# Retention and a quantised FFN on eight cores: a first chunk normalised by two engines, parameters ahead of k, earlier weight casts, attention weights cast DRAM to DRAM in chunks 2 and 3

## The chip, the cores and the metric

The kernel runs on one Trainium2 chip, on 8 of its cores at once. Each core takes 4 of the 32 sequences and works without the others; all weights are given to every core. The metric is the device time of the slowest core in microseconds (us). Engines are named as the profile names them: PE is TensorE's matmuls (PEld its weight loads), DVE is VectorE, ACT is ScalarE, POOL is GpSimd, SP is SyncE.

## The reference

A layer norm without weights, and two branches on the normalised rows that are added to x: retention (attention with a decay in place of the softmax, H = 16 heads of 64) with a group norm over each head, and an FFN whose weights are int32 and are scaled by 1/127.

```
x = x + attn(layernorm(x)) + ffn(layernorm(x))          # x: 32 sequences of 2048 tokens, C = 1024
attn: q, k, v = xn @ wq.T, xn @ wk.T, xn @ wv.T          # weights f32, 1024 x 1024
      scores = (q k^T) * gamma_h ** (i - j)  for i >= j, else 0
      y = scores @ v;  y = (y - mean) * rsqrt(var + 1e-5) * gn_w + gn_b   # over time and head width
      return y @ wo.T
ffn:  h = silu(xn @ (wg/127).T) * (xn @ (wu/127).T)      # 3072 wide
      return h @ (wd/127).T
```

## The kernel before, in words

**Tiling.** The code is written engine by engine, with semaphores, and each engine runs its list in the order in which it stands. A core goes through its sequences s = 0 to 3. One sequence is 4 chunks of 512 tokens (4 tiles of 128 rows each). The attention part of a sequence is 16 units u (chunk c = u // 4, group of heads g = u % 4). In a unit TensorE projects v for 256 columns (`proj_v`, two products of 16 matmuls, L947) and q and k for two pairs of heads (`proj_qk`, L956), with the retention of earlier pairs between: k transposed, the chunk's state product, the product of q with the carried state (`ret_cross`, L991), scores, and scores times v. Then come 4 FFN chunks f of the same sequence (f = 4s to 4s + 3): 24 pairs of gate and up products (L1109), and the down projection together with wo. For f = 0, 1, 2 the down projection is plain: 8 weight blocks of 32 matmuls each (`plain`, L1144). From f = 3 on it is a form with seven products per 2x2 block (`down`, L1174), whose combined weights `s_n` VectorE and ScalarE compute once in the chunks before and store.

**Normalisation.** "Job n" normalises chunk n. VectorE takes statistics of four f32 tiles (`ln_stats`, L617), TensorE sums them over partitions, VectorE makes means and variances (`ln_params`, L636 to L640), GpSimd makes the scales by a power (`ln_scale`, L443) and applies both in four pieces per tile into the buffers `xtm0` and `xtm1` (`ln_apply`, L452), and VectorE transposes each tile into `xn` (`turn`, L650). Job 0 runs before the first unit, job 1 during chunk 0, and TensorE's first unit of a chunk waits until all four tiles are transposed (`x_ev`). Semaphore `aff` counts applied tiles. Job 2 runs in chunk 1 and job 3 in chunk 2; jobs of later sequences run inside FFN chunks.

**Weights.** The twelve f32 pieces of wq, wk, wv (128x2048 each, `wa`) are loaded raw and cast on chip, seven by ScalarE and five by GpSimd (the string "aaappappappa" says which), into the ring slots 0 to 2 and into `sums`. Six stores by SyncE (`store_a`) then keep the cast weights in DRAM as `s_a` for the later sequences; semaphore `a_st` counts them, and every load that overwrites their source waits for it. The int32 FFN weights are cast DRAM to DRAM by GpSimd's DMA queue: 12 blocks of gate and up (`s_gu`), then 8 of down and wo (`s_d`), 20 in all, each issued by `stage` in four quarters. All weights of the FFN then come through a ring of five 1 MB slots (R = 5), which SyncE fills strictly in order (`ring_load`); in the first sequence each load waits for its cast. The pace of the casts is one line in GpSimd's unit loop, with the rest issued after the sixteenth unit:

```
while 14 * staged < 16 * (u - 1):
    stage(staged)
    staged += 1
...
while s == 0 and staged < NW + 8:
    stage(staged)
    staged += 1
```

**GpSimd's order in a unit:** casts of `s_gu` or `s_d` that are due, in units 0 to 2 casts of raw pieces, the scaled states of the two pairs (`state`, L467 for `rt` and L471 for `rl`), then, in the units where a job is due, `ln_scale` and `ln_apply`. In the FFN chunks it runs the job of the next sequence and issues the stores of `out`.

**VectorE's order in a unit:** evacuation of q, k and scores, state updates, statistics of y for the group norm, and the pieces of the job at fixed places between them; `ln_params` stands behind the first k.

## Time and profile before

| | us |
|---|---|
| median of 3 runs | 3067.42 |
| lowest and highest of them | 3066.18, 3610.45 |
| the profiled execution as a whole | 3057.16 |
| its span on the slowest core | 3055.6 |

| core | 0 | 1 | 2 | 3 | 4 | 5 | 6 | 7 |
|---|---|---|---|---|---|---|---|---|
| span | 3055.0 | 3046.3 | 3055.6 | 3047.0 | 3054.4 | 3043.7 | 3047.2 | 3048.8 |

| engine on the slowest core | busy us | share of the span |
|---|---|---|
| PE | 2959.9 | 97% |
| DVE | 1451.5 | 48% |
| POOL | 551.6 | 18% |
| ACT | 473.5 | 15% |

The trace is that of the slowest core, core 2. Its times count from the start of the span; a row of the trace in order of time gives the start, the length, the engine and the line of an instruction, and in brackets how long the engine was idle before it and what released it. One of the three runs took 3610.45, disturbed as a whole; the other two agree with each other.

### The profile page before, as it was taken

How to read it: one execution, taken by the hardware profiler on the slowest of the kernel's cores; microseconds unless marked ns; L12 is line 12 of the kernel's file. 1: busy time of each engine (PE TensorE's matmuls, PEld its weight loads, DVE VectorE, ACT ScalarE, POOL GpSimd, SP SyncE). 2: the span in 40 equal slices, each digit the busy share in tenths (PEclk: the TensorE clock that was granted, in tenths of full speed). 3: DMA queues.
4: the chain of work that ended last, by engine and by line, in shares of the span. 5: the costliest groups of instructions: out<-in, count | busy, mean ns of one | idle time of the engine just before them, and what ended most of it. 6: DMA issues, size and time to landing. Idle time of an engine off the chain costs nothing.

```text
span 3055.6 us, 49245 instructions; the slowest of 8 cores (3043.7 to 3055.6 us)
## 1 busy us (share of the span) xinstructions
PE 2959.9 (97%) x17222; PEld 1517.1 (50%) x17544; DVE 1451.5 (48%) x3200; ACT 473.5 (15%) x791; POOL 551.6 (18%) x750
## 2 busy tenths in 40 slices
PE   5899989999999999999999999999999999999999
PEld 3565434444466544444456654444445664444444
DVE  5775123225377643443547653435345765342323
ACT  2222111111022211010112220101011222010110
POOL 4543201002022130110103221101011324000000
PEclk9999989999999999999999999999999999999999
DMA  8899987766810257768580126685865013858576
GB/s 263 174 161 174 210 248 217 240 214 227 301 65 15 84 183 272 253 239 292 218 278 29 35 91 226 240 291 220 291 235 193 29 43 125 275 194 290 208 251 214
DMA packets 141612, 596.56 MB, mean 195 GB/s; under 512 B 42176, under 2 KB 42944, under 8 KB 85824
## 3 DMA queue, kind: packets, MB, share of 16 engines
q1 hardware_dynamic: 84096, 526.15, 49.9%
q0 software_dynamic: 49920, 52.56, 8.5%
q10 hardware_dynamic: 7360, 14.68, 2.5%
q8 instruction: 151, 2.47, 0.3%
q14 instruction: 85, 0.70, 0.1%
HBM read 559.67 MB, written 75.50 MB: 208 GB/s over the span
## 4 chain that ended last, share of the span: by engine, by line
PE 91%; DVE 4%; issue 2%; another core or an unknown queue 1%; DMA 1%; POOL 1%; DVEq 0%; SPq 0%; POOLq 0%
PE pb L1109 43%; PE pb L1174 20%; PE pb L956 12%; PE pb L947 6%; PE pb L1144 4%; PE pb L1002 1%; PE pb L1018 1%; DVE sb_st L617 1%; PE pb L965 1%; PE pb L975 1%; DVE sb_ut L699 1%; PE pb L991 1%; DVE sb_xn L650 1%; DMA sb_ring<-s_d 1%
## 5 line engine op out<-in xcount | busy, mean ns | idle before, releaser
L1109 PE MATMUL pb<-sb_xn,sb_ring 128*128 128x512 bf16 x6017 | 1324.9, 379 | 7.1 <-issue 0.6
L1109 PEld LDWEIGHTS pb<-sb_xn,sb_ring 128*128 128x128 bf16 x6144 | 600.3, 98 | 720.2
L852 DVE SCALAR_TENSOR_TENSOR sb_ha<-pb,sb_silu 128x512 bf16<-128x512 f32 x384 | 265.5, 691 | 737.1 <-PE pb L1109 737.0
L597 ACT ACTIVATE sb_silu<-pb 128x512 f32<-128x512 f32 x384 | 229.2, 597 | 1608.6 <-PE pb L1109 1608.6
L1174 PE MATMUL pb<-sb_ring,sb_ha 128*128 128x512 bf16 x1225 | 288.4, 379 | 1.2
L1174 PE MATMUL pb<-sb_ring,sb_sums 128*128 128x512 bf16 x1225 | 272.4, 379 | 1.2
L467 POOL TENSOR_TENSOR sb_rt<-sb_ut,sb_gm 128x384 bf16<-128x384 f32 x128 | 127.9, 999 | 627.7 <-DVE sb_ut L699 627.5
L956 PE MATMUL pb<-sb_xn,sb_ring 128*128 128x512 bf16 x964 | 219.5, 379 | 9.1 <-issue 8.1
L956 PE MATMUL pb<-sb_xn,sb_sums 128*128 128x512 bf16 x960 | 217.8, 379 | 10.2 <-issue 10.0
L1174 PEld LDWEIGHTS pb<-sb_ring,sb_sums 128*128 128x128 bf16 x1248 | 122.1, 98 | 147.2
L1174 PEld LDWEIGHTS pb<-sb_ring,sb_ha 128*128 128x128 bf16 x1248 | 122.1, 98 | 147.2
L526 POOL DMA_DIRECT2D out<-sb_xt x48 | 26.3, 547 | 927.6 <-DVE sb_xt L773 857.5
L679 DVE TENSOR_TENSOR sb_ha<-pb,sb_mask 128x512 bf16<-128x512 f32 x256 | 163.9, 681 | 0.2
L452 POOL TENSOR_SCALAR sb_xtm<-sb_xt,sb_lnp 128x256 bf16<-128x256 f32 x256 | 148.7, 595 | 24.8 <-DVE sb_xn L650 20.0
L956 PEld LDWEIGHTS pb<-sb_xn,sb_sums 128*128 128x128 bf16 x1024 | 94.8, 98 | 112.2
L956 PEld LDWEIGHTS pb<-sb_xn,sb_ring 128*128 128x128 bf16 x1024 | 95.4, 98 | 110.9
L947 PE MATMUL pb<-sb_ring,sb_xn 128*128 128x256 bf16 x1024 | 122.0, 280 | 22.1 <-DVE sb_xn L650 22.1
L1144 PE MATMUL pb<-sb_ring,sb_ha 128*128 128x512 bf16 x565 | 127.4, 385 | 8.2 <-DMA sb_ring<-s_d 7.6
L547 ACT ACTIVATE sb_ha<-pb 128x512 bf16<-128x512 f32 x128 | 76.4, 597 | 378.4 <-PE pb L965 374.7
L443 POOL TENSOR_TENSOR sb_lnp<-sb_lnp,sb_mhalf 128x16 f32<-128x16 f32 x16 | 46.8, 2927 | 449.0 <-DVE sb_lnp L640 449.0
L947 PEld LDWEIGHTS pb<-sb_ring,sb_xn 128*128 128x128 bf16 x1024 | 102.6, 100 | 43.1 <-issue 22.6
L659 DVE TENSOR_TENSOR sb_ha<-pb,sb_dq 128x512 bf16<-128x512 f32 x128 | 88.2, 689 | 64.5 <-PE pb L956 63.8
(102 smaller groups left out, 2392.2 us busy)
## 6 DMA issues: line engine op xcount, KB each, us to landing
sb_ring<-s_gu SPq DMA_DIRECT2D x192, 1024.0 KB, 6.5
sb_ring<-s_n SPq DMA_DIRECT2D x182, 1024.0 KB, 5.4
sb_xt<-xq SPq DMA_DIRECT2D x64, 512.0 KB, 8.7
sb_xt<-x SPq DMA_DIRECT2D x64, 512.0 KB, 7.8
out<-sb_xt POOLq DMA_DIRECT2D x60, 512.0 KB, 9.8
sb_ring<-s_d SPq DMA_DIRECT2D x24, 1024.0 KB, 8.0
s_gu<-wgu POOLq DMA_DIRECT2D x12, 1024.0 KB, 46.9
sb_ring<-s_a SPq DMA_DIRECT2D x9, 1024.0 KB, 7.0
```

The source lines that it names most:

```text
L452: m = e.tensor_scalar(quad(xtm[mt % 2], g), quad(xt[mt], g), lnp[:, i:i + 1], lnp[:, 32 + i:33 + i], ALU.add, ALU.mult)
L467: e.tensor_tensor(rt[p % 2][:].rearrange("p (s n) -> p s n", s=3), ut[p % 2][:].rearrange("p (s n) -> p s n", s=3), gmp.unsqueeze(1).to_br ...
L547: e.activation(ktm[p % 2], pb[3][:], AF.Copy).then_inc(t_ev, 1)
L597: e.activation(silu[fm % 2][:], pb[(2 * fm) % 3][:], AF.Silu, scale=INV127).then_inc(g_ev, 1)
L659: e.tensor_mul(qh[p % 4].rearrange("p (s t) -> p s t", s=4), pb[2 if p % 2 == 0 else 1][:].rearrange("p (s t) -> p s t", s=4), cst["dq"][: ...
L679: e.tensor_mul(at[p % 2][:, 512 * hh:512 * (hh + 1)].rearrange("p (s t) -> p s t", s=4), pb[5 + hh][:].rearrange("p (s t) -> p s t", s=4), ...
L852: e.scalar_tensor_tensor(ha[:, 512 * fm:512 * (fm + 1)], pb[(2 * fm + 1) % 3][:], INV127 * INV127, silu[fm % 2][:], ALU.mult, ALU.mult).th ...
L947: m = e.matmul(pb[i][:, 256 * t:256 * (t + 1)], xn_at(c, kc)[:, 128 * mt:128 * (mt + 1)], w[:, o:o + 256], start=kc == 0, stop=kc == 7)
L956: m = e.matmul(pb[bank][:], w[:, o:o + 128], xn_at(c, kc), start=kc == 0, stop=kc == 7)
L1109: m = e.matmul(pb[tile % 3][:], wt[:, o:o + 128], xn_at(i, kc), start=kc == 0, stop=kc == 7)
L1144: m = e.matmul(pb[b][:], a_tile(f, 2 * j + n)[:, 128 * mt:128 * (mt + 1)], wt[:, o:o + 512], start=q == 0 and n == 0, stop=q == 7 and n == ...
L1174: m = e.matmul(pb[(4 if step % 2 == 0 else 6) + t][:], lhs, wt[:, 512 * pos:512 * (pos + 1)], start=step < 2 and half + pos == 0, stop=ste ...
```

## The change

It has five parts.

1. *The first job on two engines.* The power of job 0 is taken in two halves of 8 columns. VectorE applies tiles 0 and 1 itself (semaphore `aff0`) and transposes each at once; GpSimd applies tiles 2 and 3, into two buffers inside `ha` that are free then (`xn_raw`), so that nobody waits for `xtm`. TensorE's first v waits for one transposed tile at a time. ScalarE runs one small activation ahead of its first cast.
2. *Job 1 earlier.* GpSimd applies all of job 1 in unit g = 2, the first half ahead of the second state of that unit; the transposes move to the end of unit 2 and to the middle of unit 3. In every job inside a chunk `ln_params` stands ahead of the first k instead of behind it.
3. *The pace of the casts.* 20 in place of 16 in the line above: the last of the 20 is issued in unit 15, and the loop behind the units goes.
4. *s_a.* The six stores from the chip and the waits for them go. GpSimd casts `s_a` from `wa` DRAM to DRAM with twelve DMAs of half a block each, six behind the stores of `out` of chunk 1 and six behind those of chunk 2. Ring loads of v, q and k for the later sequences wait for all twelve (`staged_a`).
5. *Layout.* A cast piece is written contiguously (columns 0 to 2047 or 2048 to 4095 of its slot), and the matmuls' offsets follow.

The core of the diff:

```diff
-            return t.rearrange("p (k n) -> p k n", k=8)[:, :, 256 * part:256 * part + 256]
+            return t[:, 2048 * part:2048 * (part + 1)]
...
+        def applied(n, mt):
+            return (aff0, mt + 1) if n == 0 and mt < 2 else (aff, 4 * n + mt - 1)
+        def xn_raw(n, mt):
+            return at[mt - 2] if n == 0 and mt > 1 else xtm[mt % 2][:]
         def quad(t, g):
-            return t[:].rearrange("p (k g f) -> p k g f", k=8, g=4)[:, :, g, :]
+            return t.rearrange("p (k g f) -> p k g f", k=8, g=4)[:, :, g, :]
...
+                    e.wait_ge(staged_a, 16 * 12)
                     src = dram["s_a"][("v", "q", "k").index(kind)]
...
-            def store_a(i):
-                hf, kind = divmod(i, 3)
-                for part in range(2):
-                    e.wait_ge(*cast_of[6 * hf + 3 * part + kind])
-                e.dma_start(out=dram["s_a"][i], in_=proj_w(("v", "q", "k")[kind], 0, hf)).then_inc(a_st, 16)
...
+            def stage_a(j):
+                hf, part, kind = j // 6, j // 3 % 2, j % 3
+                e.dma_start(out=dram["s_a"][3 * hf + kind][:, 2048 * part:2048 * (part + 1)].rearrange(
+                    "p (a n) -> a p n", a=2), in_=dram["wa"][j].rearrange("p (a n) -> a p n", a=2)
+                    ).then_inc(staged_a, 16)
             def ln_scale(n):
                 e.wait_ge(ln_v, 23 * n + 23)
-                e.tensor_tensor(lnp[:, 32:48], lnp[:, 16:32], cst["mhalf"][:], ALU.pow).then_inc(ln_p, 1)
-                e.wait_ge(ln_p, n + 1)
+                for o, w in ((0, 8), (8, 8)) if n == 0 else ((0, 16),):
+                    e.tensor_tensor(lnp[:, 32 + o:32 + o + w], lnp[:, 16 + o:16 + o + w],
+                                    cst["mhalf"][:, 0:w], ALU.pow).then_inc(ln_p, 1)
+                e.wait_ge(ln_p, n + 2)
             def ln_apply(n, mt):
                 e.wait_ge(x_in[mt], 16 * (xjob[("ln", n)] + 1))
-                if 4 * n + mt >= 2:
+                if n > 0:
                     e.wait_ge(x_ev, 4 * n + mt - 1)
                 for g in range(4):
                     i = 4 * mt + g
-                    m = e.tensor_scalar(quad(xtm[mt % 2], g), quad(xt[mt], g), lnp[:, i:i + 1],
+                    m = e.tensor_scalar(quad(xn_raw(n, mt), g), quad(xt[mt][:], g), lnp[:, i:i + 1],
                                         lnp[:, 32 + i:33 + i], ALU.add, ALU.mult)
...
             ln_scale(0)
-            for mt in range(4):
+            for mt in (2, 3):
                 ln_apply(0, mt)
...
-                        while 14 * staged < 16 * (u - 1):
+                        while 14 * staged < 20 * (u - 1):
                             stage(staged)
...
                         cast(3 * u + 4)
-                    if u > 0:
-                        state(s, 2 * u - 1)
-                    if n is not None and g == (2 if n == 1 else 1):
+                    if n == 1 and g == 2:
                         ln_scale(n)
                         ln_apply(n, 0)
                         ln_apply(n, 1)
-                    if n is not None and g == (3 if n == 1 else 2):
+                    if u > 0:
+                        state(s, 2 * u - 1)
+                    if n is not None and n > 1 and g == 1:
+                        ln_scale(n)
+                        ln_apply(n, 0)
+                        ln_apply(n, 1)
+                    if n is not None and g == 2:
                         ln_apply(n, 2)
                         ln_apply(n, 3)
                 state(s, NP - 2)
                 state(s, NP - 1)
-                while s == 0 and staged < NW + 8:
-                    stage(staged)
-                    staged += 1
...
                         e.dma_start(out=dram["out"][f, mt], in_=xt[mt][:]).then_inc(out_st[mt], 16)
+                    for j in range(6 * f - 6, 6 * f) if 1 <= f < 3 else ():
+                        stage_a(j)
...
+            e.wait_ge(c_in["mhalf"], 16)
+            e.activation(warm[:], cst["mhalf"][:, 0:8], AF.Copy)
             for j in range(3):
                 cast(j)
...
                 e.wait_ge(l_pe, n + 1)
-                e.wait_ge(aff, 4 * n)
+                if n > 0:
+                    e.wait_ge(*applied(n - 1, 3))
...
             ln_params(0)
-            for mt in range(4):
+            e.wait_ge(ln_p, 1)
+            for mt in range(2):
+                for g in range(4):
+                    i = 4 * mt + g
+                    m = e.tensor_scalar(quad(xtm[mt][:], g), quad(xt[mt][:], g), lnp[:, i:i + 1],
+                                        lnp[:, 32 + i:33 + i], ALU.add, ALU.mult)
+                m.then_inc(aff0, 1)
                 turn(0, mt)
+            turn(0, 2)
+            turn(0, 3)
...
                         y_stats(s, 2 * u - 3)
-                    if n == 1:
-                        if g == 1:
-                            ln_stats(n, 0)
-                    elif n is not None:
-                        if g == 0:
-                            ln_stats(n, 0)
-                        elif g == 3:
-                            turn(n, 2)
-                            turn(n, 3)
-                    evac_k(s, 2 * u)
                     if n is not None and g == (2 if n == 1 else 1):
                         ln_params(n)
+                    if n == 1 and g == 1 or n is not None and n > 1 and g == 0:
+                        ln_stats(n, 0)
+                    elif n is not None and g == 3:
+                        turn(n, 2)
+                        turn(n, 3)
+                    evac_k(s, 2 * u)
                     evac_q(s, 2 * u + 1)
                     if u > 0:
                         state(s, 2 * u - 1)
                     evac_s(s, 2 * u)
-                    if n == 1:
-                        if g == 1:
-                            ln_stats(n, 1)
-                        elif g == 3:
-                            turn(n, 0)
-                            turn(n, 1)
-                    elif n is not None:
-                        if g == 0:
-                            ln_stats(n, 1)
-                            ln_stats(n, 2)
-                        elif g == 2:
-                            turn(n, 0)
-                            turn(n, 1)
+                    if n == 1 and g == 1 or n is not None and n > 1 and g == 0:
+                        ln_stats(n, 1)
+                        ln_stats(n, 2)
+                    elif n is not None and n > 1 and g == 2:
+                        turn(n, 0)
+                        turn(n, 1)
                     evac_k(s, 2 * u + 1)
                     if u > 0:
                         y_stats(s, 2 * u - 2)
-                    if n == 1:
-                        if g == 1:
-                            ln_stats(n, 2)
-                            ln_stats(n, 3)
-                            ln_sums(n)
-                        elif g == 3:
-                            turn(n, 2)
-                            turn(n, 3)
-                    elif n is not None and g == 0:
+                    if n == 1 and g == 1 or n is not None and n > 1 and g == 0:
                         ln_stats(n, 3)
                         ln_sums(n)
+                    elif n == 1 and g == 2:
+                        turn(n, 0)
+                        turn(n, 1)
...
                     mt = 2 * i + t
+                    if s == 0 and u == 0:
+                        e.wait_ge(x_ev, mt + 1)
                     for kc in range(8):
-                        o = 512 * kc + 256 * (g % 2)
+                        o = 2048 * (g % 2) + 256 * kc
                         m = e.matmul(pb[i][:, 256 * t:256 * (t + 1)], xn_at(c, kc)[:, 128 * mt:128 * (mt + 1)],
...
-                    if g == 0:
+                    if g == 0 and ug > 0:
                         e.wait_ge(x_ev, 4 * (4 * s + c + 1))
```

Line numbers of the kernel after stand some 6 to 20 higher than before, so the same statement has another number in the two lists of a pair below; "x4" is four instructions in a row, and the digits in names are the numbers of the buffers.

**First place: VectorE ahead of the first unit.** Before, `sb_xtm` holds tiles that GpSimd has normalised, and VectorE only transposes them (L650):

```order
L640 SCALAR_TENSOR_TENSOR sb_lnp<-pb3,sb_lnq 128x16
L650 STREAM_TRANSPOSE sb_xn<-sb_xtm0 128x8x128
L650 STREAM_TRANSPOSE sb_xn<-sb_xtm1 128x8x128
L650 STREAM_TRANSPOSE sb_xn<-sb_xtm0 128x8x128
L650 STREAM_TRANSPOSE sb_xn<-sb_xtm1 128x8x128
L787 MEMSET sb_ul 128x1024
L788 MEMSET sb_rl1 128x1024
```

After, L797 is the normalisation of tiles 0 and 1 on VectorE, from the raw tiles `sb_xt`, and `sb_ha` holds the two tiles that GpSimd normalises:

```order
L652 SCALAR_TENSOR_TENSOR sb_lnp<-pb3,sb_lnq 128x16
L797 TENSOR_SCALAR sb_xtm0<-sb_xt0,sb_lnp 128x8x32 x4
L662 STREAM_TRANSPOSE sb_xn<-sb_xtm0 128x8x128
L797 TENSOR_SCALAR sb_xtm1<-sb_xt1,sb_lnp 128x8x32 x4
L662 STREAM_TRANSPOSE sb_xn<-sb_xtm1 128x8x128
L662 STREAM_TRANSPOSE sb_xn<-sb_ha 128x8x128 x2
L807 MEMSET sb_ul 128x1024
L808 MEMSET sb_rl1 128x1024
```

Eight instructions have come in, and each of the first two tiles is transposed right behind its own.

**Second place: GpSimd in unit 2 and at the head of unit 3.** Before: `sb_lnp` is the power and the scales of job 1, `sb_rt` and `sb_rl` are the scaled states, the CAST is the last raw piece, and `s_gu` the cast of an FFN weight block:

```order
L429 CAST sb_sums<-sb_xn 128x8x256
L467 TENSOR_TENSOR sb_rt1<-sb_ut1,sb_gm 128x384
L471 TENSOR_TENSOR sb_rl0<-sb_ul,sb_gm 128x128
L443 TENSOR_TENSOR sb_lnp<-sb_lnp,sb_mhalf 128x16
L452 TENSOR_SCALAR sb_xtm0<-sb_xt0,sb_lnp 128x8x32 x4
L452 TENSOR_SCALAR sb_xtm1<-sb_xt1,sb_lnp 128x8x32 x4
L438 DMA s_gu<-wgu 4x128x1024
L467 TENSOR_TENSOR sb_rt0<-sb_ut0,sb_gm 128x384
```

After:

```order
L427 CAST sb_sums<-sb_xn 128x2048
L448 TENSOR_TENSOR sb_lnp<-sb_lnp,sb_mhalf 128x16
L458 TENSOR_SCALAR sb_xtm0<-sb_xt0,sb_lnp 128x8x32 x4
L458 TENSOR_SCALAR sb_xtm1<-sb_xt1,sb_lnp 128x8x32 x4
L473 TENSOR_TENSOR sb_rt1<-sb_ut1,sb_gm 128x384
L477 TENSOR_TENSOR sb_rl0<-sb_ul,sb_gm 128x128
L458 TENSOR_SCALAR sb_xtm0<-sb_xt2,sb_lnp 128x8x32 x4
L458 TENSOR_SCALAR sb_xtm1<-sb_xt3,sb_lnp 128x8x32 x4
L436 DMA s_gu<-wgu 4x128x1024
L473 TENSOR_TENSOR sb_rt0<-sb_ut0,sb_gm 128x384
```

The power and the first two tiles have moved ahead of the state of buffer 1, and the third and fourth tile (`sb_xt2`, `sb_xt3`) from behind the cast DMA of unit 3 to ahead of it.

**Third place: GpSimd in FFN chunks 1 to 3 of the first sequence.** Before, with `out` the stores of four tiles and L443, L452 the job of the second sequence:

```order
L529 DMA out<-sb_xt 128x1024 x4
L443 TENSOR_TENSOR sb_lnp<-sb_lnp,sb_mhalf 128x16
L452 TENSOR_SCALAR sb_xtm<-sb_xt,sb_lnp 128x8x32 x16
L529 DMA out<-sb_xt 128x1024 x4
L443 TENSOR_TENSOR sb_lnp<-sb_lnp,sb_mhalf 128x16
L452 TENSOR_SCALAR sb_xtm<-sb_xt,sb_lnp 128x8x32 x16
```

After, where L441 is `stage_a`:

```order
L536 DMA out<-sb_xt 128x1024 x4
L448 TENSOR_TENSOR sb_lnp<-sb_lnp,sb_mhalf 128x16
L458 TENSOR_SCALAR sb_xtm<-sb_xt,sb_lnp 128x8x32 x16
L536 DMA out<-sb_xt 128x1024 x4
L441 DMA s_a<-wa 2x128x1024 x6
L448 TENSOR_TENSOR sb_lnp<-sb_lnp,sb_mhalf 128x16
L458 TENSOR_SCALAR sb_xtm<-sb_xt,sb_lnp 128x8x32 x16
```

Six DMAs now stand behind the stores of a chunk, ahead of the next power; the same follows once more behind the next chunk's stores.

## Rows read from the trace of the kernel before

**Rows 1.** The page's first line: span of the slowest core and of all.

```profile
span 3055.6 us, 49245 instructions; the slowest of 8 cores (3043.7 to 3055.6 us)
```

**Rows 2.** Busy time by stretch: stretch, length, engines (xinstructions), granted clock, DMA share, GB/s.

```profile
450.00:1000.00 550.00, 542.47 (x3206) 281.30 (x3265) 251.82 (x512) 89.09 (x147) 88.06 (x128) 1.00 0.54 180
```

**Rows 3.** Order of time, first 36 us: start, length, engine line op [idle before <-releaser].

```profile
15.90 2.93 POOL L443 TENSOR_TENSOR sb_lnp<-sb_lnp,sb_mhalf 128x16 f32<-128x16 f32 x1 [15.22 <-DVE sb_lnp L640]
...
16.76 1.28 ACT L537 ACT_TABLE_LOAD   x1 [16.76 <-DMA sb_yt<-wa]
...
19.08 8.58 POOL L452 TENSOR_SCALAR sb_xtm<-sb_xt,sb_lnp 128x256 bf16<-128x256 f32 x16 [0.25 <-POOL sb_lnp L443]
...
27.76 1.25 DVE L650 STREAM_TRANSPOSE sb_xn<-sb_xtm 128x1024 bf16<-128x1024 bf16 x1 [0.89 <-POOL sb_xtm L452]
...
29.26 6.52 PE L947 MATMUL pb<-sb_ring,sb_xn 128*128 128x256 bf16 x32 [14.42 <-DVE sb_xn L650]
```

**Rows 4.** Order of time, GpSimd's third cast and TensorE's third unit.

```profile
47.28 1.89 POOL L429 CAST sb_sums<-sb_yt 128x2048 bf16<-128x2048 f32 x1 [13.08 <-DMA sb_yt<-wa]
...
55.92 3.66 PE L947 MATMUL pb<-sb_sums,sb_xn 128*128 128x256 bf16 x32
```

**Rows 5.** Waits of TensorE: line, waited for, us in total, times, longest.

```profile
PE pb L947 <- DVE sb_xn L650: 22.1, 2, 14.4
```

**Rows 6.** Order of time, end of the first chunk's units and chunk 1.

```profile
67.75 0.17 DVE L640 SCALAR_TENSOR_TENSOR sb_lnp<-pb,sb_lnq 128x16 f32<-128x16 f32 x1
...
69.91 1.00 POOL L467 TENSOR_TENSOR sb_rt<-sb_ut,sb_gm 128x384 bf16<-128x384 f32 x1 [2.61 <-DVE sb_ut L699]
...
71.28 2.93 POOL L443 TENSOR_TENSOR sb_lnp<-sb_lnp,sb_mhalf 128x16 f32<-128x16 f32 x1
...
74.52 4.31 POOL L452 TENSOR_SCALAR sb_xtm<-sb_xt,sb_lnp 128x256 bf16<-128x256 f32 x8 [0.31 <-POOL sb_lnp L443]
...
74.72 0.22 PE L991 MATMUL pb<-sb_ha,sb_rl 128*128 128x128 bf16 x1
...
92.13 5.82 PE L947 MATMUL pb<-sb_ring,sb_xn 128*128 128x256 bf16 x32 [7.66 <-DVE sb_xn L650]
```

**Rows 7.** Order of time, TensorE in the down projection of chunk 0.

```profile
380.22 7.07 PE L1144 MATMUL pb<-sb_ring,sb_yt 128*128 128x512 bf16 x32
...
408.68 9.70 PE L1144 MATMUL pb<-sb_ring,sb_ha 128*128 128x512 bf16 x31 [7.58 <-DMA sb_ring<-s_d]
...
418.22 2.11 PE L1109 MATMUL pb<-sb_xn,sb_ring 128*128 128x512 bf16 x9
```

**Rows 8.** GpSimd's last cast issue, and that DMA: size, us from issue to landing.

```profile
279.36 1.11 POOL L438 DMA_DIRECT2D s_d<-wd  x1
...
s_d<-wd POOLq DMA_DIRECT2D x1, 1024.0 KB, 113.0
```

**Rows 9.** Order of time, the power over 8 columns in the group norm.

```profile
292.24 1.66 POOL L509 TENSOR_TENSOR sb_gs<-sb_gs,sb_mhalf 128x8 f32<-128x8 f32 x1 [11.77 <-DVE sb_gs L919]
```

**Rows 10.** Order of time, loads of x in chunk 2 and their first use.

```profile
570.95 2.42 SPq L289 DMA_DIRECT2D sb_xt<-xq  x4
...
581.61 1.39 DVE L617 BATCH_NORM_STATS2 sb_st<-sb_xt 128x6 f32<-128x256 f32 x4
...
584.46 0.69 DVE L852 SCALAR_TENSOR_TENSOR sb_ha<-pb,sb_silu 128x512 bf16<-128x512 f32 x1 [1.45 <-PE pb L1109]
```

**Rows 11.** Stretch 120 to 140 us, and the loads' queue from 100 to 200 us.

```profile
120.00:140.00 20.00, 19.52 (x188) 13.62 (x190) 15.08 (x30) 5.38 (x10) 14.72 (x21) 1.00 0.65 124
...
q1 hardware_dynamic: 1557, 8.15, 29.1%
```

**Rows 12.** DMA issues beside casts (issued at 184 to 191, at 199): median us to landing.

```profile
sb_xt<-x SPq DMA_DIRECT2D x2, 512.0 KB, 15.0
...
sb_ring<-s_gu SPq DMA_DIRECT2D x2, 1024.0 KB, 28.4
```

**Rows 13.** Order of time, SyncE's first loads of s_a.

```profile
812.56 7.23 SPq L348 DMA_DIRECT2D sb_ring<-s_a  x3
```

25 lines of the change are left out of this document (10 added, 15 removed).

## The prediction

> **What bounds the kernel now.** I read the page first, for the span: 3055.6 us on the slowest core [rows 1]. The execution took 3057.2 us as a whole, so 1.6 us lie around the span; the median of the runs shown is 3067.4, that is 10.2 above this execution. The sum below is made against 3057.2 and then moved up by 10.2. Next I read the busy time by stretch: from 450 to 1000 us TensorE is busy 542.5 of 550 us at the full clock [rows 2], and the later chunks repeat what runs there. So nothing that the change does can shorten the time after 420 us by much. It can give back what is lost before, or lose something new behind.
>
> What is lost before stands in three places, read from the waits of TensorE and then from the order of time:
> - *The start.* TensorE's first projection (v) starts at 29.26, behind four transposes, the last of which ends at 27.76 + 1.25 = 29.0. They follow GpSimd, which computes the scales from 15.90 to 18.83 and then normalises sixteen pieces in 8.58 us, 0.54 each [rows 3]. The 32 matmuls of this v take 6.52 us, 204 ns each, against 3.66 us (114 ns) for the same 32 later [rows 3, 4]: TensorE came from a long idle time and runs at 1.2 GHz, the lower of its two levels.
> - *Chunk 1.* The two waits of v for transposed rows sum to 22.1 us [rows 5]; the second is 7.66 us and ends at 92.13, and the v behind it again takes 5.82 instead of 3.66 [rows 6].
> - *The down projection of chunk 0.* TensorE has finished a weight block at 380.22 + 7.07 = 387.3, waits for the next, waits 7.58 for the last, and starts the following chunk at 418.2 [rows 7]. These are 30.9 us for two blocks of 32 matmuls that take about 7.0 each at the full clock, so **17 us** are lost. The last block is late because its cast from int32, DRAM to DRAM, was issued at 279.36 and landed 113.0 us later, at 392.4 [rows 8].
>
> **The change part by part.** *First chunk.* The scales of tiles 0 and 1 come from an 8-column power: 1.66 [rows 9] instead of 2.93, so they are there at 15.90 + 1.66 = 17.6. VectorE then normalises tile 0 in four instructions. No row shows this operation on VectorE. It is bounded by nothing below and by GpSimd's 0.54 each above [rows 3]; I take the four BATCH_NORM_STATS2 that read the same 128x256 f32, 1.39 [rows 10], as they stream as many columns on the same engine. With the transpose of 1.25 tile 0 is ready at 20.3, and v, which now waits for one tile at a time, starts at about 20.5. Tile 1 follows on VectorE at 20.3 + 1.39 + 1.25 = 22.9. Meanwhile GpSimd ends its second power at 19.2 and tiles 2 and 3 at 21.4 and 23.5; VectorE transposes them by 24.2 and 25.4. At 1.63 per quarter of v (6.52 / 4, still the lower level) the quarters end at 22.2, 24.8, 26.4 and 28.1. Before, v ended at 35.8: **7.7 us**. That the two engines work side by side is what GpSimd's pieces show so far: 0.54 each beside VectorE's transposes [rows 3] and 4.31 / 8 = 0.54 beside its other work [rows 6]. The Trainium skill (SBUF — State Buffer, Who interferes with whom) speaks against it for this operation: VectorE's tensor_scalar can enter a mode that takes the port pair it shares with GpSimd, and whoever issues second blocks for the whole instruction. By the rows the sum is the -29 below, by that rule the second rival's -25.
>
> ScalarE's table load (1.28, from 16.76 [rows 3]) goes ahead of the first weights. With it in place the first cast would end at 18.0 + 1.9 (GpSimd's for the same size [rows 4]) = 19.9, just ahead of v; so it is worth nothing here, and would cost a microsecond if v started at 19.
>
> *Weights.* The third unit's v needs a cast that GpSimd started at 47.28, after waiting 13.08 for its load, and ended at 49.2. It ran at 55.92 [rows 4]; 7.7 earlier would be 48.2. The loads get no faster, so 1.0 is lost again: TensorE is 6.7 us ahead there. That casts are written contiguously is costed at nothing: the bytes are the same.
>
> *Chunk 1.* The parameters were ready at 67.75 + 0.17, but GpSimd's power started at 71.28, as the state update (69.91) stood ahead of it [rows 6]. Now the update stands behind: power at 67.9 - 6.7 = 61.2, then 2.93 and 4.31 with 0.3 between, so tiles 0 and 1 are normalised at 68.8, where it was 78.8. The first part of the update, 1.00, ends at 69.8. TensorE asks for it at 74.8 - 6.7 = 68.1 (the product at 74.72 opens the pair that reads it): a **new wait of 1.7 us**. GpSimd's second half ends at 74.6 and the last transpose at about 76. TensorE comes to v of chunk 1 at 92.13 - 7.66 - 6.7 + 1.7 = 79.5, and with 0.5 for two transposes that VectorE now does ahead of the state in this unit at 80.0. It does not wait and stays at 2.4 GHz, so v ends at 83.7 instead of 97.95: 14.2. In unit 6 two casts are issued instead of one, 1.1 each [rows 8], ahead of two state updates; I take 0.2 of that. **Start: -14.** Parameters ahead of k exchange two things that the same product waits for: nothing in the other chunks.
>
> *Casts further ahead, s_a stores gone.* The last four casts were issued after the sixteenth unit; now the last stands in it. An earlier issue helps only as far as the DMA engines have room: their share is 0.65 from 120 to 140, so 7 us are free there. And six stores of 1.05 MB leave: 29.1% of 100 us for 8.15 MB is 3.6 us per MB, 22 us in all [rows 11]. (SyncE's queue loses the waits ahead of these stores; the loads behind were not late.) The last cast then lands about 29 us earlier, at 363. TensorE, 14 ahead, wants the block at 387.3 + 7.0 - 14 = 380.3, and its load took 408.68 - 392.4 = 16.3, so the cast has to land by 364. It just does. **Down projection: -17**; the other end is nothing recovered, and then less of the start too (first rival).
>
> *s_a cast in chunks 2 and 3.* GpSimd issues twelve casts of half size, six behind the out stores of chunk 1 and six behind those of chunk 2, some 7 us of its time before it has the next power to do. They run beside the loads of x for the next normalisation: the first is issued at 570.95 and used at 581.61, 10.7 later [rows 10]. Beside outstanding casts such loads took 15.0 [rows 12], so VectorE would stand 4.3 us at the first tile. The gated products queue behind it; it has 1.45 idle before the next one [rows 10], and TensorE goes on for two tiles of 1.8, less the 0.7 of the product, so 4.3 us are covered: nothing. If the loads came like two ring loads beside casts, 28.4 [rows 12], the fourth tile would be late by some 9 and TensorE lose about 5 in each chunk. So 0 to 10, and as the x rows are nearer I take **+2** for both chunks.
>
> Sum: -14 - 17 + 2 = **-29**. 3057.2 - 29 = 3028.2, and by the runs shown 3067.4 - 29 = **3038.4 us**.
>
> **The rivals.**
> 1. *The last cast sets the gain.* With the last cast x earlier TensorE starts the second chunk at 418.2 - x at best. If only the free 7 us are used, the gain is 7 - 2 and the time 3062; with half of the 29 it is 3055. For it: a latency of 113.0 [rows 8] says that the engines were full. Against: there is less to move. 3046 to 3062, chance 0.2.
> 2. *The two halves of the normalisation do not overlap.* Then VectorE's first four instructions can stand behind a power (1.66) and the next four behind GpSimd's pieces (4 x 0.54 = 2.1): v 3.8 later, the start is worth 10: 3042, or 3046 if the weights lose more. Against it: the 0.54 above. Chance 0.12.
> 3. *Slower than before.* SyncE's load of v for the second sequence now waits for all twelve casts of s_a; q, k and the next chunk's weights queue behind it. It was issued at 812.56 [rows 13], so SyncE comes to it at 783. Each microsecond later costs up to one, and the change is slower from 783 + 29 = 812. The second six are issued at about 670, so a cast would have to take over 140 us; the longest took 113.0 [rows 8]. If one took 170, the time would be 3095. Chance 0.03.
> 4. *More than the sum.* If the 10.2 us by which the runs shown are longer are the same wait for the last block, they go too: 3028. Chance 0.05.
>
> **How the numbers follow.** The forecast has 0.6; its own range is 3034 to 3046 (start -16 to -10, chunks 2 and 3 at 0 to 6). The whole range reaches up into the first rival without its worst part, and down to the fourth: 3027 to 3056. Two per cent, about what a measurement of this kernel can tell from no change, are 61 us, and the losses named above (29 before the first v, 8 and 2 at chunk 1, 17) sum to less: faster by over 2% has 0.02, slower the 0.03 of the third rival, within 2% 0.95.
>
> **What would show it.** First v at 20 to 21, ended by 28 to 29; v of chunk 1 at about 80 without a wait, 3.7 us long, with a short wait for the state just ahead; no wait for down weights in chunk 0 and the next chunk's start at 387; x loads of chunks 2 and 3 at about 15 us and next to no new idle time there. A start of the next chunk at 400 or later, with a wait for the last block still in the trace, makes the first rival right; VectorE's pieces at over 0.6 each the second; a wait of SyncE for s_a the third. The prediction is wrong if TensorE's time after 420 us changes by more than 10.

## The result, and the profile after

The changed kernel is slower by a quarter of a per cent: ratio to the kernel before 1.0023, 95% interval 1.0013 to 1.0033, some 7 us of 3067. Forecast were 3038, 29 us less, and a range from 3027 to 3056. The page's first line:

```profile
span 3064.1 us, 49243 instructions; the slowest of 8 cores (3052.0 to 3064.1 us)
```

The waits of TensorE in the first 1000 us of the slowest core, core 0 (line, waited for, us in total, times, longest), the four that matter:

```profile
PE pb L997 <- POOL sb_rt L473: 23.1, 5, 8.5
...
PE pb L1115 <- DVE sb_ha L856: 11.2, 4, 7.4
...
PE pb L953 <- DVE sb_xn L662: 6.7, 2, 5.7
PE pb L971 <- DVE sb_ha L681: 6.2, 7, 1.5
```

Of the two waits that the change was to remove, the 22.1 for transposed rows [rows 5] is down to 6.7, all of it at the start, and none for down weights is left [rows 7]. Two others stand in their place: 23.1 for the scaled state that GpSimd makes (L997 is `ret_cross`), and 11.2 in the gate products, where VectorE is late.

As the cores differ by up to 12 us, stages are compared by the mean over the eight, from marks read in each trace: the first evacuation of v in chunk 1, and VectorE's first gated product in FFN chunks 0, 1, 3 and 4 (the 1st, 25th, 73rd and 97th). "FFN 0 to 1" is the time from one of these marks to the next, and each row is one execution. Cores and executions whose granted clock was lowered for a time are left out here and below, so that of run 5 cores 0 to 3, 6 and 7 are read, of run 6 cores 4 and 5, and of run 7 cores 0, 1, 4 and 5.

| us, mean over cores | v of chunk 1 | FFN 0 starts | FFN 0 to 1 | FFN 1 to 3 | FFN 3 to 4 | span |
|---|---|---|---|---|---|---|
| before | 94.7 | 262.9 | 152.4 | 277.3 | 343.8 | 3049.7 |
| changed | 87.2 | 267.2 | 141.4 | 283.4 | 353.6 | 3058.5 |

The profiled execution of the kernel before is a quick one: its 3057.16 is the shortest time of that kernel in any run. On the mean of its cores it has 3049.7, where 51 others, timed beside the later runs, have 3051.1 to 3072.5, and 3058.0 on the mean; the 3058.5 of the changed kernel lies among its 15 (3054.9 to 3064.3). So part of the difference of 8.8 can belong to the executions and not to the change. FFN 0 to 1 is the stretch to doubt, with 142.2 to 158.7 from core to core in this one execution before; the two stretches behind it repeat to 2 us in runs 2, 3 and 10 below, which have no casts of `s_a`.

As read from the table, the start gains 7.5; between chunk 1 and FFN chunk 0 this turns into a loss of 4.3; the down projection of chunk 0 gains 11.0; chunks 1 and 2 lose 6.1, chunk 3 and what follows up to chunk 4 loses 9.8. Behind that nothing changes (2013 us in both).

**The start.** In order of time on the slowest core (start, length, engine, line, instruction, idle before and what ended it):

```profile
17.11 1.38 DVE L797 TENSOR_SCALAR sb_xtm<-sb_xt,sb_lnp 128x256 bf16<-128x256 f32 x4 [1.93 <-POOL sb_lnp L448]
18.86 4.59 POOL L458 TENSOR_SCALAR sb_ha<-sb_xt,sb_lnp 128x256 bf16<-128x256 f32 x8 [0.25 <-POOL sb_lnp L448]
19.77 1.67 DVE L797 TENSOR_SCALAR sb_xtm<-sb_xt,sb_lnp 128x256 bf16<-128x256 f32 x4
19.99 1.86 PE L953 MATMUL pb<-sb_ring,sb_xn 128*128 128x256 bf16 x8 [5.66 <-DVE sb_xn L662]
22.93 5.28 PE L953 MATMUL pb<-sb_ring,sb_xn 128*128 128x256 bf16 x24 [1.08 <-DVE sb_xn L662]
...
47.77 1.90 POOL L427 CAST sb_sums<-sb_yt 128x2048 bf16<-128x2048 f32 x1 [13.11 <-DMA sb_yt<-wa]
49.63 0.99 POOL L473 TENSOR_TENSOR sb_rt<-sb_ut,sb_gm 128x384 bf16<-128x384 f32 x1
50.77 0.27 PE L997 MATMUL pb<-sb_ha,sb_rl 128*128 128x128 bf16 x1 [5.14 <-POOL sb_rt L473]
55.88 3.66 PE L953 MATMUL pb<-sb_sums,sb_xn 128*128 128x256 bf16 x32
...
74.18 0.22 PE L997 MATMUL pb<-sb_ha,sb_rl 128*128 128x128 bf16 x1 [0.98 <-POOL sb_rt L473]
84.63 3.66 PE L953 MATMUL pb<-sb_ring,sb_xn 128*128 128x256 bf16 x32
```

The first v stands at 19.99, not 29.26, and ends at 22.93 + 5.28 = 28.2. But GpSimd's third cast waits 13.11 for its raw weights, as before [rows 4], the scaled state stands behind it in GpSimd's list, TensorE waits 5.14 for it, and the third unit's v is at 55.88, where it was 55.92 (56.3 on the mean over the cores, 54.9 before): the whole gain is lost. The v of chunk 1 at 84.63 has no wait and takes 3.66 instead of 7.66 of wait and 5.82 [rows 6]; that gain is new.

**Units 12 to 15.** The same view, GpSimd and TensorE:

```profile
155.42 2.22 POOL L436 DMA_DIRECT2D s_gu<-wgu  x2
177.96 1.17 POOL L436 DMA_DIRECT2D s_d<-wd  x1
...
226.61 1.09 POOL L436 DMA_DIRECT2D s_d<-wo  x1 [14.24 <-issue]
227.72 1.00 POOL L473 TENSOR_TENSOR sb_rt<-sb_ut,sb_gm 128x384 bf16<-128x384 f32 x1
228.87 0.26 PE L997 MATMUL pb<-sb_ha,sb_rl 128*128 128x128 bf16 x1 [7.63 <-POOL sb_rt L473]
...
236.93 1.13 POOL L436 DMA_DIRECT2D s_d<-wo  x1 [6.44 <-issue]
...
263.73 1.13 POOL L436 DMA_DIRECT2D s_d<-wd  x1 [16.14 <-issue]
264.88 1.00 POOL L473 TENSOR_TENSOR sb_rt<-sb_ut,sb_gm 128x384 bf16<-128x384 f32 x1
266.03 0.27 PE L997 MATMUL pb<-sb_ha,sb_rl 128*128 128x128 bf16 x1 [8.54 <-POOL sb_rt L473]
```

"issue" in a bracket of GpSimd is time in which it waits for no semaphore: it stands at the DMA that it is about to issue. When it is let go is told by the DMA issues (size, us from issue to landing) of the casts 11, 12 and 13, issued at 155.42, 156.53 and 177.96:

```profile
s_gu<-wgu POOLq DMA_DIRECT2D x1, 1024.0 KB, 70.9
s_gu<-wgu POOLq DMA_DIRECT2D x1, 1024.0 KB, 80.1
s_d<-wd POOLq DMA_DIRECT2D x1, 1024.0 KB, 85.5
```

They land at 226.3, 236.6 and 263.5. Casts 18, 19 and 20 are issued at 226.61, 236.93 and 263.73: each 0.2 to 0.3 us after the cast seven places ahead of it has landed. So it is at all 13 waits of over 1 us at an issue that the eight cores have. GpSimd's queue takes seven of these casts, and the eighth holds the engine, with the states behind it.

**Chunks 2 and 3.** The four loads of x in chunk 2 on the slowest core, with six casts out (us to landing), and VectorE and TensorE there in order of time:

```profile
sb_xt<-xq SPq DMA_DIRECT2D x4, 512.0 KB, 24.4
```

```profile
587.23 1.41 DVE L628 BATCH_NORM_STATS2 sb_st<-sb_xt 128x6 f32<-128x256 f32 x4 [11.33 <-DMA sb_xt<-xq]
...
589.37 4.43 PE L1115 MATMUL pb<-sb_xn,sb_ring 128*128 128x512 bf16 x10 [7.43 <-DVE sb_ha L856]
```

And chunk 3, first on core 4, then on core 1:

```profile
701.82 0.43 DVE L746 TENSOR_TENSOR sb_sums<-sb_ha 128x512 bf16<-128x512 bf16 x1 [11.81 <-DMA s_n<-sb_sums]
...
703.59 30.71 PE L1115 MATMUL pb<-sb_xn,sb_ring 128*128 128x512 bf16 x128 [7.55 <-DVE sb_ha L856]
```

```profile
728.68 1.40 DVE L628 BATCH_NORM_STATS2 sb_st<-sb_xt 128x6 f32<-128x256 f32 x4 [11.14 <-DMA sb_xt<-xq]
...
730.83 4.43 PE L1115 MATMUL pb<-sb_xn,sb_ring 128*128 128x512 bf16 x10 [8.18 <-DVE sb_ha L856]
```

The loads of x take 24.4 us, where they were used 10.7 after their issue before [rows 10]; VectorE stands 11.33 at the first tile and TensorE 7.43. In chunk 3 two DMAs are late. On cores 4 and 5, which lose most there (359.1 and 357.6 from FFN 3 to 4), VectorE wants to write the first sums of the seven-product form into a buffer out of which combined weights (`s_n`) are still being stored. On the other six it is a load of x again, at which VectorE stands 2.9 to 11.1.

### The profile page after: what moved, and what is told of

Its sections match the earlier page's. It is cut to its first block, busy times and chain, and to the rows that moved or that the text cites. A ratio compares the mean times of both kernels' runs of the same rounds, so it can differ in the third digit from the quotient of the medians.

```text
span 3064.1 us, 49243 instructions; the slowest of 8 cores (3052.0 to 3064.1 us)
## 1 busy us (share of the span) xinstructions
PE 2962.5 (97%) x17222; PEld 1518.0 (50%) x17544; DVE 1453.8 (47%) x3208; ACT 473.7 (15%) x792; POOL 560.8 (18%) x755
## 3 DMA queue, kind: packets, MB, share of 16 engines
q0 software_dynamic: 74688, 58.94, 11.1%
## 4 chain that ended last, share of the span: by engine, by line
PE 89%; DVE 5%; issue 4%; DMA 2%; POOL 1%; SPq 0%; DVEq 0%; POOLq 0%
PE pb L1115 41%; PE pb L1180 20%; PE pb L962 11%; PE pb L953 6%; PE pb L1150 5%; DMA sb_xt<-xq 2%; PE pb L1008 1%; PE pb L1024 1%; DVE sb_ut L711 1%; DVE sb_st L628 1%; PE pb L971 1%; PE pb L997 1%; PE pb L981 1%; DVE sb_xn L662 1%; DVE sb_ha L691 0%
## 5 line engine op out<-in xcount | busy, mean ns | idle before, releaser
L1115 PE MATMUL pb<-sb_xn,sb_ring 128*128 128x512 bf16 x6017 | 1328.2, 379 | 18.5 <-DVE sb_ha L856 11.2
L962 PE MATMUL pb<-sb_xn,sb_sums 128*128 128x512 bf16 x960 | 218.8, 380 | 10.3 <-issue 10.2
L691 DVE TENSOR_TENSOR sb_ha<-pb,sb_mask 128x512 bf16<-128x512 f32 x256 | 163.9, 681 | 21.5 <-PE pb L1024 21.4
L458 POOL TENSOR_SCALAR sb_xtm<-sb_xt,sb_lnp 128x256 bf16<-128x256 f32 x240 | 140.2, 598 | 23.6 <-DVE sb_xn L662 19.1
L448 POOL TENSOR_TENSOR sb_lnp<-sb_lnp,sb_mhalf 128x16 f32<-128x16 f32 (+1 forms) x17 | 47.2, 2775 | 447.8 <-DVE sb_lnp L652 447.8
L953 PE MATMUL pb<-sb_sums,sb_xn 128*128 128x256 bf16 x1024 | 117.0, 273 | 0.0
## 6 DMA issues: line engine op xcount, KB each, us to landing
out<-sb_xt POOLq DMA_DIRECT2D x60, 512.0 KB, 11.5
```

The lines of the kernel that those rows point to most:

```text
L458: m = e.tensor_scalar(quad(xn_raw(n, mt), g), quad(xt[mt][:], g), lnp[:, i:i + 1], lnp[:, 32 + i:33 + i], ALU.add, ALU.mult)
L691: e.tensor_mul(at[p % 2][:, 512 * hh:512 * (hh + 1)].rearrange("p (s t) -> p s t", s=4), pb[5 + hh][:].rearrange("p (s t) -> p s t", s=4), ...
L953: m = e.matmul(pb[i][:, 256 * t:256 * (t + 1)], xn_at(c, kc)[:, 128 * mt:128 * (mt + 1)], w[:, o:o + 256], start=kc == 0, stop=kc == 7)
L962: m = e.matmul(pb[bank][:], w[:, o:o + 128], xn_at(c, kc), start=kc == 0, stop=kc == 7)
L1115: m = e.matmul(pb[tile % 3][:], wt[:, o:o + 128], xn_at(i, kc), start=kc == 0, stop=kc == 7)
```

## The experiments

Three theories stand behind what follows. Q: the full cast queue makes the loss in units 12 to 15. X: loads of x beside the casts of `s_a` make the loss in chunks 2 and 3. W: the raw weights take the start's gain, and what is left of it is job 1's. All kernels are made from the changed one. Ratios are to the kernel before, with their 95% interval; runs 5, 6 and 8 have none.

| us, mean over cores | v of chunk 1 | FFN 0 starts | FFN 0 to 1 | FFN 1 to 3 | FFN 3 to 4 | span | ratio |
|---|---|---|---|---|---|---|---|
| 1 old pace | 88.8 | 255.3 | 150.1 | 283.5 | 357.5 | 3059.4 | 1.0008 (0.9997 to 1.0019) |
| 2 old stores of s_a | 88.0 | 304.2 | 141.5 | 276.5 | 343.9 | 3078.8 | 1.0082 (1.0064 to 1.0100) |
| 3 both: the start alone | 88.3 | 258.5 | 163.9 | 276.6 | 345.4 | 3057.0 | 0.9991 (0.9976 to 1.0006) |
| 4 s_a behind the normalisation | 88.1 | 254.7 | 153.7 | 304.8 | 368.3 | 3094.4 | 1.0139 (1.0120 to 1.0158) |
| 5 casts in halves | 88.8 | 319.8 | 141.4 | 283.4 | 356.3 | 3113.8 | |
| 6 job 1 as before | 95.2 | | | | | | |
| 7 late casts held back | 86.8 | 256.6 | 141.4 | 279.7 | 355.7 | 3046.3 | 0.9973 (0.9947 to 1.0000) |
| 8 as 7, s_a one at a time | 87.1 | 256.5 | 142.9 | 295.5 | 376.5 | 3084.3 | |
| 9 half of the stores late | 88.0 | 266.2 | 150.8 | 278.4 | 346.4 | 3054.6 | 0.9981 (0.9963 to 0.9999) |
| 10 stores, a pace below full | 88.1 | 263.6 | 160.1 | 276.6 | 343.8 | 3056.7 | 0.9997 (0.9977 to 1.0016) |
| 11 as 7, s_a a chunk earlier | 87.0 | 256.7 | 144.7 | 290.2 | 344.6 | 3049.1 | 0.9992 (0.9980 to 1.0003) |

**1. The old pace.**

```diff
-                        while 14 * staged < 20 * (u - 1):
+                        while 14 * staged < 16 * (u - 1):
...
+                while s == 0 and staged < NW + 8:
+                    stage(staged)
+                    staged += 1
```

> The changed kernel with the old pace of the casts (16 in place of 20, and the rest of the 20 casts behind unit 15); all else of the change stays. Theory Q (full queue): GpSimd's issue of a cast stands as long as seven casts are outstanding, and the states behind it are late. Then the waits of TensorE for the state rt in units 12 to 15 (7.6 and 8.5 us on the slowest core) go, the first gate product comes at about 255 us on the mean of the cores where it was 267.2, and since the DMA engines had no room anyway the last cast lands at nearly the same time: from the first gate product of chunk 0 to that of chunk 1 some 141 to 148 us, ratio to the kernel before 0.998 to 1.001. Rival P: the early pace is what frees the down projection; then this stretch goes back to 152 us and the time stays where the change left it, 1.002.

No wait of GpSimd at an issue is left up to 500 us on any core, and FFN chunk 0 starts at 255.3, as Q has it. But rival P is right as well on the stretch behind: 150.1, where the new pace makes 141.4; and the last cast lands at 374 to 383, not at nearly the same time as in the changed kernel (328 to 341). Why is seen in the busy share of the DMA engines (last but one number) of core 3, first the changed kernel, then this one:

```profile
100.00:150.00 50.00, 47.11 (x430) 30.78 (x428) 39.72 (x86) 12.38 (x22) 26.79 (x37) 1.00 1.02 135
150.00:200.00 50.00, 48.22 (x423) 30.08 (x421) 42.94 (x93) 11.18 (x20) 27.57 (x38) 1.00 1.05 131
```

```profile
100.00:150.00 50.00, 47.87 (x435) 31.24 (x433) 40.67 (x88) 12.37 (x22) 26.75 (x37) 1.00 0.67 119
150.00:200.00 50.00, 48.22 (x425) 30.34 (x424) 43.17 (x94) 11.18 (x20) 26.75 (x37) 1.00 0.86 136
```

The early casts of the new pace fill the 100 us in which the old one leaves a third and a seventh of the DMA engines' time. The late ones fill only the queue, as run 7 shows.

**2 and 3. The old stores of s_a**, with the new pace and with the old one: `store_a`, its waits and `a_st` put back, `stage_a` and `staged_a` taken out.

> The changed kernel with the six stores of s_a from the chip and their waits put back, and no casts of s_a DRAM to DRAM; the new pace and the start stay. Theory X (loads of x behind casts): the 6 us lost in chunk 2 and the 10 us lost in chunk 3 go, so from the first gate product of chunk 1 to that of the fifth FFN chunk it takes 621 us as before the change, where it took 637. With the stores back the casts are slower, so GpSimd's waits at the issue are as long or longer, and the down projection of chunk 0 waits again for some microseconds: ratio to the kernel before 0.997 to 1.001. Rival O: the loss in chunks 2 and 3 comes from the new order of VectorE or from the pace; then it stays, and the ratio is over 1.002.

> The changed kernel with the old pace and the old stores of s_a: what is left is the start (first normalisation on two engines, job 1 earlier, parameters ahead of k, layout). If the last cast sets the end of chunk 0, the 7 us gained at unit 4 are there at the first gate product (about 255.5 on the mean) and are lost again in the down projection, which then takes 155 to 160 us to the next chunk's first gate product: ratio 0.999 to 1.000. If the casts follow GpSimd's units, which come earlier too, about half is kept: 0.998.

Without casts of `s_a` the stretches from FFN chunk 1 on are those of the kernel before in both, to 2 us. So the casts make the loss there, as X has it, and rival O falls. In run 2 the stores slow the casts, and GpSimd stands for 81.3 us at three issues, the first in unit 9; its waits, and TensorE's, on the slowest core:

```profile
POOL s_d L448 <- issue: 44.0, 2, 35.4
POOL s_gu L448 <- issue: 37.3, 1, 37.3
PE pb L1001 <- POOL sb_rt L479: 65.0, 7, 30.2
```

Here too each issue is let go 0.3 us after the cast seven ahead has landed (cast 12 at 194.16, cast 5 landed at 193.8). That this would cost 0.8% was not foreseen (0.997 to 1.001 was expected), and the wait that was expected in the down projection doesn't come: 141.5. Run 3 shows what the start is worth alone: 4.4 us of it reach FFN chunk 0 and are lost there, as that stretch grows by 11.5 to 163.9 (155 to 160 was expected; part of the 11.5 can be the quick execution that it is compared with). The time is the same within its interval.

**4 and 8. Other places for the casts of s_a.** In 4, with the old pace, all six stand behind the normalisation of the next sequence; in 8, with the pace of 7, they go one at a time, the first of each four at product 11:

```diff
                         for mt in range(4):
                             ln_apply(n, mt)
+                    for j in range(6 * f - 6, 6 * f) if 1 <= f < 3 else ():
+                        stage_a(j)
```

```diff
+                    for k in range(1, 4) if 1 <= f < 4 else ():
+                        e.wait_ge(h_ev, 24 * f + 14 + 3 * k)
+                        stage_a(4 * f - 4 + k)
```

> The changed kernel with the old pace, and with the twelve casts of s_a issued behind the normalisation of the next sequence in chunks 1 and 2 instead of behind the stores of out. Theories Q and X together: no wait of VectorE for loads of x over 2 us in chunks 1 to 3, no wait of TensorE for rt over 3 us in units 12 to 15; 637 us from the second to the fifth FFN chunk become 621 to 625, ratio to the kernel before 0.994 to 0.997. Rival E: whatever runs beside the twelve casts is late, wherever they stand; then TensorE waits in the same chunks for weights or for residual rows, 10 us or more, and the ratio is 0.999 or more.

> As the run with the held-back pace, and the twelve casts of s_a go one at a time: four each in chunks 1, 2 and 3, at the gate products 11, 17, 20 and 23, behind the statistics of the next sequence's rows. Theory X: what hurts are loads of x beside several outstanding casts; one cast at a time is over in 13 us and no x is loaded there until product 17, so 621 to 625 us from the second to the fifth FFN chunk (637 with the change), ratio to the kernel before 0.993 to 0.996. Rival E: the casts cost the same wherever they stand (as when all six stood behind the normalisation, where the chunks lost 16, 12 and 24 us): then 637 or more and 0.998 or more.

Both fail, and rival E is right in that whatever runs beside these casts is late. The price isn't the same everywhere: from FFN 1 to 4 run 4 pays 52 us and run 8 51, where the change pays 16. Waits of VectorE from 400 to 800 us in run 4 on core 0, those for stores of `s_n` and loads of x:

```profile
DVE sb_ul L729 <- DMA s_n<-sb_sums: 43.5, 1, 43.5
DVE sb_sums L749 <- DMA s_n<-sb_sums: 28.1, 1, 28.1
DVE sb_st L631 <- DMA sb_xt<-xq: 17.4, 1, 17.4
```

TensorE waits 23.9 us behind the 28.1 and 13.5 behind the 17.4, and another 10.2 for down weights of chunk 1. X was thus too narrow: x is one of three victims. Run 8 takes 295.5 + 376.5 = 672.0 us from FFN chunk 1 to 4, 36.6 more than run 7 with its bursts. Spread out, the casts meet all of these: on core 0 TensorE waits 9.6 us behind loads of x, 12.5 behind stores of `s_n`, and 4.3 for its first v of the next sequence, which is loaded from `s_a`.

**5. Casts in halves.** Each of the 20 casts is issued as two DMAs of half the columns.

> The changed kernel with each of the 20 casts issued as two DMAs of half the size, one behind the other; pace and bytes stay. It asks what fills GpSimd's queue. Theory Q-bytes: what counts is what is still to be moved; then up to fourteen halves are outstanding, GpSimd's waits at the issue sum to 9 to 40 us as in the change, and the time is within 10 us of it. Rival Q-count: what counts is the number of DMAs; then no issue comes through with seven halves outstanding, the casts run with half of the bytes in the queue, GpSimd stands at nearly every second issue from unit 3 on, over 100 us in all, and the span is 50 us or more longer.

Waits of GpSimd on core 0:

```profile
POOL s_d L437 <- issue: 45.9, 3, 23.4
POOL s_gu L437 <- issue: 30.7, 3, 16.7
```

Some 77 us, over the 40 of theory Q-bytes and under the 100 of rival Q-count; the span is 55 longer on the mean (3113.8 against 3058.5), and the rule is its own: on core 0 half 8 is issued at 96.91 and half 2 landed at 96.6, half 12 at 110.70 and half 6 at 110.4. Six halves fill the queue, where seven whole casts did. It is the number of DMAs that counts, nearly, and not their bytes. Later ones that have landed don't make room while the oldest is out: half 16 is held for 16.7 us while only five others are out, until half 10, the oldest of them, lands. What exactly is counted stays open.

**6. Job 1 at its old place**, with the first normalisation still on two engines.

> The changed kernel with job 1 and the parameters at their old places (state ahead of power, transposes in unit 3, parameters behind k); the first normalisation on two engines stays, and so do the pace and the casts of s_a. Theory W (raw weights): the 9 us that the first v comes earlier are lost by the third unit, whose v needs a cast that waits for its load; then TensorE again waits some 7 us for transposed rows ahead of chunk 1, and the first v of chunk 1 is evacuated at 94 to 95 us on the mean (94.7 before the change, 87.2 with it): the gain at chunk 1 belongs to job 1. Rival V: the start carries through and job 1 adds to it; then it comes at about 88.

On core 5, with TensorE ahead of chunk 1 in order of time, the wait for transposed rows is back [rows 6]:

```profile
89.84 6.26 PE L965 MATMUL pb<-sb_ring,sb_xn 128*128 128x256 bf16 x32 [7.29 <-DVE sb_xn L658]
```

Cores 4 and 5 evacuate it at 96.8 and 93.5, before at 95.1 and 94.1: theory W. Nothing of the 9 us is left at chunk 1 without the new order of job 1.

**7. The late casts held back.** The early pace stays, and the last four come later:

```diff
-                        while 14 * staged < 20 * (u - 1):
+                        while staged < (2, 3, 5, 6, 8, 9, 10, 12, 13, 15, 16, 16, 17, 18)[u - 2]:
...
+                while s == 0 and staged < NW + 8:
+                    stage(staged)
+                    staged += 1
```

> The changed kernel with a pace that keeps its early casts and holds back the late ones: issued by the end of units 2 to 15 are 2, 3, 5, 6, 8, 9, 10, 12, 13, 15, 16, 16, 17, 18 (the change: 2, 3, 5, 6, 8, 9, 10, 12, 13, 15, 16, 18, 19, 20), the last two behind unit 15; the change's casts of s_a stay. Theory Q: never more than seven outstanding, so no wait at the issue; first gate product at about 255.5 on the mean as with the old pace, the DMA engines are as full as with the new one, the last cast lands at 330 to 340, and chunk 0 takes 141 to 143 from its first gate product to the next chunk's: 397 on the mean (415 before, 408.6 with the change). Chunks 2 and 3 still lose their 16, so the ratio to the kernel before is 0.998 to 1.000. Rival P: the early issue of the last four is what helps; then 150 as with the old pace and 1.001.

Both gains of Q at once: 256.6 and 141.4, so FFN chunk 1 starts at 398.0 (expected 397; 415.3 before), with no wait of GpSimd at an issue up to 500 us on the four cores; on core 0 the last cast landed at 338.3. The 14 us by which FFN 1 to 4 is still longer than before are the casts of `s_a`. The ratio is 0.9973, with 1.0 at the edge of its interval: a gain is likely, but not certain.

**9, 10 and 11. Looking for a better place.** Run 9: three stores of `s_a` early, three behind the third load of down weights, no casts. Run 10: all six early, pace 2, 3, 4, 5, 7, 8, 9, 10, 12, 13, 14, 15, 16, 17. Run 11: run 7 with each burst one chunk earlier.

```diff
+                if loads[i] == ("d", 0, 3):
+                    for k in range(3, 6):
+                        store_a(k)
```

```diff
-                    for j in range(6 * f - 6, 6 * f) if 1 <= f < 3 else ():
+                    for j in range(6 * f, 6 * f + 6) if f < 2 else ():
```

> The changed kernel without casts of s_a: three of the six stores from the chip at their old place, the other three (from the buffer that chunk 0's combinations overwrite) held back until the fourth load of down weights, behind most of the casts; pace by the end of units 2 to 15: 2, 3, 4, 6, 7, 8, 10, 11, 12, 14, 15, 16, 17, 18, the last two behind unit 15. Theories Q and X together: half of the 22 us of stores are out of the casts' way, no issue waits over 5 us, the last cast lands at 345 to 360, chunk 0 takes 141 to 148 from its first gate product to the next chunk's (397 to 405 there on the mean), and chunks 1 to 3 take the 621 us of the kernel before: ratio 0.993 to 0.997. Rival S: any store ahead of chunk 0 costs the casts as much as the later casts cost the chunks; then the last cast lands at 370 or later and the ratio is 0.998 or more.

> The changed kernel with all six stores of s_a from the chip at their old place, no casts of s_a, and a pace held just below the full queue: 2, 3, 4, 5, 7, 8, 9, 10, 12, 13, 14, 15, 16, 17 by the end of units 2 to 15, the last three behind. It separates the pace from the stores: with the new pace the stores filled the queue (waits at the issue of 37 and 35 us) and cost 0.8%. Theory Q: here GpSimd stands for under 10 us, the first gate product comes at 255 to 262 and the last cast at 360 to 375: ratio 0.996 to 1.000. Rival S: the stores alone make it as slow as with the new pace, 1.005 or more.

> As the run with the held-back pace, with each burst of six casts of s_a one chunk earlier: behind the stores of out of chunks 0 and 1 instead of 1 and 2. With the held-back pace the burst in front of the fourth FFN chunk cost 14 us on the mean, and VectorE's longest stand there, 11 to 16 us, was for a store of combined weights (s_n) out of the buffer that it writes next; the burst in front of the third cost 4. Theory N (the second burst meets the s_n stores): no casts stand beside that store now, so the fourth FFN chunk with what follows takes 344 to 347 us to the first gate product of the fifth (357.5 there), the two bursts cost 3 to 5 each for loads of x, and the ratio is 0.992 to 0.996. Rival E: a burst costs the same anywhere; then chunks 1 and 2 lose 18 us together, and the ratio is 0.997 as there.

Run 9's interval ends just below 1, and its gain is less than theories Q and X expected: on five cores its pace still fills the queue for more than 3 us at an issue (24.6 on core 0), and the last cast lands at 372 to 398, so both marks of rival S are met. In run 10 GpSimd was to stand for under 10 us; it stands for 8.5 to 44 on the eight cores, and the last cast lands at 379 to 414, later than expected. But it has the same six stores as run 2 and is at 0.9997, where run 2 is at 1.0082: the pace decides over that 0.8%, and not the stores alone. Its down projection pays, 160.1. In run 11 FFN 3 to 4 takes 344.6, so chunk 3's loss does belong to the burst in front of it; this doesn't tell stores of `s_n` from loads of x, as neither has casts beside it there. Theory N's total is refuted: the two bursts now cost 290.2 - 277.3 = 12.9 in FFN 1 to 3, where 3 to 5 each were expected. The twelve casts cost some 14 us in run 7 and in run 11, in other places; and two cores of run 11 wait 10 us for their last down weights of chunk 0, which the bursts can't have caused, as they stand behind. No version that was tried is clearly better than 7 or 9.

## Why the prediction was wrong, step by step

Forecast were 29 us less, measured are 7 more. Three terms of the sum failed: the start, of which only job 1's part is left; the casts further ahead, whose issue was put at next to nothing; and the casts of `s_a`, which cost 16 where 2 was taken.

- *The start, -14.* "v ends at 28.1" held: the first v at 19.99 (20.5 forecast), its end at 28.2. VectorE's tensor_scalar, bounded by nothing and 0.54, took 1.38 / 4 = 0.35, just the value that was chosen. The failed term is "1.0 is lost again" at the weights. It looked at when the cast ended, and not at what stands behind it in GpSimd's list: the scaled state. All was lost there. Job 1's term held in kind: no wait, v at 3.66, a new wait of 0.98 for the state (1.7 forecast). Chunk 1 starts 7.5 earlier, not 12.1 (80.0 against 84.63 shown), and its v ends at 84.63 + 3.66 = 88.3, 9.7 earlier and not 14.2.
- *Casts further ahead.* This step failed most. Each issue was costed at 1.1 us of GpSimd and 0.2 were taken for it; on the slowest core three issues took 14.24, 6.44 and 16.14 more. On the mean the stretch from v of chunk 1 to FFN chunk 0 grew by 11.8, to 180.0; with the old pace alone put back (run 1) it is 166.5. The trace of before could have told it: read on core 3 instead of the slowest core, the issue of the last cast shows a wait of 8.0 us for no semaphore. All states were already behind GpSimd there, so it cost nothing. Waits of GpSimd, kernel before, core 3:

```profile
POOL s_d L438 <- issue: 8.0, 1, 8.0
```

- *Down projection, -17.* Right in place and size: on core 2 from the first gated product of chunk 0 to that of chunk 1 158.7 before and 141.4 after, 17.3 less. On the mean over the cores the two traces give 11.0, since the core that was read loses most there; with a less quick execution before it could be more. The last cast landed at 330, earlier than the 363 of the working.
- *s_a in chunks 2 and 3, +2, between 0 and 10.* Measured 6.1 + 9.8 = 15.9, and so the prediction's own mark of being wrong, over 10 us behind 420, is passed. The x rows came at 24.4, between the two ends of 15.0 and 28.4 and near the far one, so the choice of the near row was the mistake for chunk 2. For chunk 3 the 5 that were allowed at worst were too few on every core but one: VectorE stood up to 11.1 for x on six cores, and on two for the store of `s_n`, which no sentence named.
- *The rivals.* The first (the last cast sets the gain) and the third (SyncE waits for `s_a`) didn't come: no such wait is in the trace. The second neither: beside GpSimd's pieces of 4.59 / 8 = 0.57 VectorE's second four took 1.67 for 1.38. The Trainium skill (SBUF — State Buffer, Who interferes with whom) would have one engine stand for the other's whole instruction if VectorE is in that mode; the 0.3 us and GpSimd's 0.57 for 0.54 are all that the trace could give it here. Slower than before, with a chance of 0.03, came by mechanisms that no rival had: GpSimd's queue, and what runs beside the casts of `s_a`.
- *The sum by its own terms, on the mean:* -7.5 (start), +11.8 (full queue), -11.0 (down projection), +15.9 (s_a), which is +9.2. The spans' +8.8 is no test of this, as the stretches are cut from the same two executions; the ratio, from many, says +7. That the sum is so near to it is in part luck, with a quick execution before.
